# Score operands in two float32r parts (three products), two heads on TensorE's two row tiles

### What is the reference?

```python
# x: (4, 2048, 256), 16 heads of depth 16
x = x + causal_attention(layernorm(x), Wq, Wk, Wv, Wo)   # all keys before the query, bias -slope[h] * distance
x = x + feed_forward(layernorm(x), W_r, W_k, W_v, mu_r, mu_k)
x = x + band_attention(layernorm(x), Wq, bq, Wk, bk, Wv, bv)  # keys within 64 positions of the query
x = x + feed_forward(layernorm(x), W_r, W_k, W_v, mu_r, mu_k)

# in each attention, for each head h
scores = q @ k.T / 4 + bias         # contraction over 16 channels
out = softmax(scores) @ v
```

### What does the change do?

Queries and keys are split into two float32 parts, the first rounded to float32r, and three products of parts are kept. The 48 rows of products, the rows for position and the two for the maximum fit in 64 partitions. Heads h and h+2 of a group stand in partitions 0 to 63 and 64 to 127, and their matmuls follow one another, each on its own half of the array's rows. All score operands are float32 in memory and are read as float32r. The rows of constants are copied once from the inputs to a scratch tensor. In the causal attention a product row and a constant row alternate with a step of four; in the band attention they are contiguous. The middle step of the split (ScalarE) and the last (GpSimd) are gone.

```diff
-Q_PART = [0, 0, 1, 1, 0, 2]
-K_PART = [0, 1, 0, 1, 2, 0]
+PARTS = 2
+Q_PART = [0, 0, 1]
+K_PART = [0, 1, 0]
...
+PAIRS = H // 2
+SIDE = P // 2
+def side_of(head):
+    return head % HG // 2, head // HG * 2 + head % 2
...
-        cuts = [first + (end - first) * k // parts for k in range(parts + 1)]
-        for h in range(HG):
+        cuts = [first + (end - first) * k // parts // 2 * 2 for k in range(parts + 1)]
+        for r in range(2):
+            ... for k in range(parts) for h in (r, r + 2)]
...
-        q_local = sb("q_local", [FULL_ROWS, 2, H, QSEG], BF16)
-        k_local = sb("k_local", [FULL_ROWS, H, NK - FAR_PART], BF16)
+        q_local = sb("q_local", [P, 2, PAIRS, QSEG])
+        k_local = sb("k_local", [P, PAIRS, NK - FAR_PART])
...
+        def queries(s, h, first, width):
+            side, place = side_of(h)
+            rows = slice(SIDE * side, SIDE * (side + 1))
+            seg = q_extra[rows, 0] if s == EXTRA else q_local[rows, s]
+            return seg[:, place, first:first + width].bitcast(F32R)
...
             def fix_extra():
+                sp.wait_ge(fixed_kept, 32)
...
+            sp.dma_start(k_fixed, consts["k_fixed"]).then_inc(fixed_kept, 16)
+            sp.dma_start(q_fixed, consts["q_fixed"]).then_inc(fixed_kept, 16)
...
# scores of the causal attention
                 for a in range(2):
-                    h = 2 * pair + a
+                    h = g * HG + pair + 2 * a
...
-                    if unit.diagonal:
+                if unit.diagonal:
+                    for a in range(2):
                         mm = pe.matmul(pS[0:rows, pair, a, unit.lo:unit.lo + QW], identb[0:QW, 0:QW], mask_k[0:QW, 0:QW],
...
# scores of the band attention
-                for h in range(HG):
-                    pe.matmul(pS[:, at % 2, h, lo:hi], identb[:], mask_k[:, edge, lo:hi], start=True, stop=False)
-                    mm = pe.matmul(pS[:, at % 2, h, lo:hi], k_op[:, g * HG + h, j * P:(j + 1) * P],
-                                   q_op[:, g * HG + h, (j - 1) * P + lo:(j - 1) * P + hi], start=False, stop=True)
+                for side in range(2):
+                    pe.matmul(pS[:, at % 2, 2 * side:2 * side + 2, lo:hi], identb[:], mask_k[:, edge, lo:hi].rearrange(
+                        "p (a c) -> p a c", a=1).to_broadcast([P, 2, hi - lo]), start=True, stop=False)
+                for h in (0, 2, 1, 3):
+                    side, place = side_of(g * HG + h)
+                    of = slice(side * SIDE, side * SIDE + BAND_ROWS)
+                    mm = pe.matmul(pS[:, at % 2, h, lo:hi], k_op[of, place, j * P:(j + 1) * P].bitcast(F32R),
+                                   q_op[of, place, (j - 1) * P + lo:(j - 1) * P + hi].bitcast(F32R),
+                                   start=False, stop=h % 2 == 1)
...
-    q_parts = scratch("q_parts", [3, C, L + QSEG], BF16)
-    k_parts = scratch("k_parts", [3, C, NK], BF16)
+    q_parts = scratch("q_parts", [PARTS, C, L + QSEG])
+    k_parts = scratch("k_parts", [PARTS, C, NK])
+    q_fixed = scratch("q_fixed", [2, WINDOW_ROWS, PAIRS, QSEG])
+    k_fixed = scratch("k_fixed", [2 * FIXED, NK])
```

More of the change, by code:

```diff
@@ L20 @@
 F32 = mybir.dt.float32
+F32R = mybir.dt.float32r
 BF16 = mybir.dt.bfloat16
@@ L73, with max_rows, band_rows @@
 Q_CHUNKS = [(0, 2), (2, 3)]
[L74 to L77, removed]
-def product_rows(s):
-    return slice(s, NPROD, len(Q_PART))
+PAIRS = H // 2
+SIDE = P // 2
+SLOT = NPRODUCTS + 1
+FIXED = 16
+MAX_SLOT = FIXED - PARTS
+OWN = PARTS * len(Q_CHUNKS)
+OWN_FIRST = EXTRA * OWN
+WINDOW_ROWS = OWN_FIRST + FIXED
+BAND_ROWS = NPROD + PARTS
+def product_rows(s):
+    return slice(s, P, SLOT)
+FIXED_ROWS = slice(NPRODUCTS, P, SLOT)
+def max_rows(part):
+    return slice(SLOT * (MAX_SLOT + part) + NPRODUCTS, P, SIDE)
+def band_rows(s, side):
+    return slice(side * SIDE + s, side * SIDE + NPROD, NPRODUCTS)
+def side_of(head):
+    return head % HG // 2, head // HG * 2 + head % 2
 def size(chunk):
@@ L172, in project @@
     columns = max(size(ch) for ch in chunks)
-    rest = sb("rest", [P, 4, columns])
-    part_tiles = [sb("parts", [P, slots, 3, columns], BF16), *kept_parts]
+    part_tiles = [sb("parts", [P, slots, PARTS, columns]), *kept_parts]
     parts = [tile[:, i] for tile in part_tiles for i in range(tile.shape[1])]
@@ L225, in operand @@
     def operand(it):
-        ch, heads = chunks[it.chunk], slice(it.half * HALF_HEADS, (it.half + 1) * HALF_HEADS)
+        ch, places = chunks[it.chunk], slice(it.half * HALF_HEADS // 2, (it.half + 1) * HALF_HEADS // 2)
         if it.which == 0:
             first = ch.start - NK
-            return Q_PART, extra.queries[:, 0, heads, first:first + size(ch)]
-        return K_PART, extra.keys[:, heads, ch.start:ch.start + size(ch)]
+            return Q_PART, extra.queries[:, 0, places, first:first + size(ch)]
+        return K_PART, extra.keys[:, places, ch.start:ch.start + size(ch)]
     def sync(sp, loads_after):
@@ L281, in pool @@
     def pool(gp):
[L283 to L294, removed]
+        for c in range(2, len(chunks)):
+            norm(gp, c)
     def statistics(dve, c):
@@ L365, in high @@
             wait_past(act, parts_stored[it.n % slots], stored(it.n % slots, it.n))
-            out, source = parts[it.n % slots][:, 0, 0:cols], pQK[:, it.n % 4, 0:cols]
+            out, source = parts[it.n % slots][:, 0, 0:cols].bitcast(F32R), pQK[:, it.n % 4, 0:cols]
             if loaded:
@@ L371, in high @@
             op.then_inc(high_done, 1)
[L373 to L377, removed]
         copy_T(0)
         for c in range(len(chunks)):
[L381 to L385, removed]
+            for it in of_chunk[c]:
+                high(it)
             if c + 1 < len(chunks):
                 copy_T(c + 1)
-            mid(its[-1])
     def tensor(pe):
@@ L480, in pieces_of @@
         parts = -(-(end - first) // BANK)
-        cuts = [first + (end - first) * k // parts for k in range(parts + 1)]
-        for h in range(HG):
-            out += [Piece(n, h, i, cuts[k], cuts[k + 1] - cuts[k], k, s != EXTRA and k == parts - 1) for k in range(parts)]
+        cuts = [first + (end - first) * k // parts // 2 * 2 for k in range(parts + 1)]
+        for r in range(2):
+            out += [Piece(n, h, i, cuts[k], cuts[k + 1] - cuts[k], k, s != EXTRA and k == parts - 1)
+                    for k in range(parts) for h in (r, r + 2)]
     return out
@@ L635, in project_and_attend_full, with keys @@
         N_C, N_QK = 3, (1 + NPRODUCTS, 1 + 2 * NPRODUCTS)
-        SPLIT_STEPS = 5
+        SPLIT_STEPS = 2
         FILL_SPLIT = len(KEY_TILES) // 2
[L640 to L648, removed]
+        PLACES = [(0, HG // 2), (HG // 2, PAIRS)]
+        def queries(s, h, first, width):
[3 more added lines that the diff above has]
+            return seg[:, place, first:first + width].bitcast(F32R)
+        def keys(h, first, width):
+            side, place = side_of(h)
+            rows = slice(SIDE * side, SIDE * (side + 1))
+            of = (k_extra[rows, place, first:first + width] if first < FAR_PART else
+                  k_local[rows, place, first - FAR_PART:first - FAR_PART + width])
+            return of.bitcast(F32R)
         pS_banks = [pS[:, i // 2, i % 2] for i in range(4)]
@@ L710, in load_products, with fix_keys @@
                     if lo < hi:
-                        sp.dma_start(dst[:, lo:hi], by_depth[m, :, lo - m * HALF_HEADS:hi - m * HALF_HEADS]
+                        sp.dma_start(dst[:, lo:hi], by_place[m, :, lo - m * PAIRS // CH:hi - m * PAIRS // CH]
                                      ).then_inc(signal, 16)
[L714 to L717, removed]
+            def fix_keys(dst, first, end, lo, hi, signal):
+                sp.dma_start(dst[FIXED_ROWS, lo:hi], k_fixed[:, first:end].rearrange(
+                    "j (p t) -> j p t", p=1).to_broadcast([2 * FIXED, hi - lo, end - first])).then_inc(signal, 16)
@@ L718, in load_keys, with fix_queries @@
+            def fix_queries(dst, s, lo, hi, signal):
+                first = OWN_FIRST - s * OWN
+                sp.dma_start(dst[FIXED_ROWS, lo:hi], q_fixed[:, first:first + FIXED, lo:hi]).then_inc(signal, 16)
+            def load_keys(dst, first, end, places, signal):
+                fix_keys(dst, first, end, *places, signal)
                 for s in range(NPRODUCTS):
-                    load_products(dst[product_rows(s)], k_parts[K_PART[s], :, first:end], heads, signal)
-            def load_queries(dst, s, heads, signal):
-                lo, hi = heads
+                    load_products(dst[product_rows(s)], k_parts[K_PART[s], :, first:end], places, signal)
@@ L723, in load_queries @@
+            def load_queries(dst, s, places, signal):
                 cols = slice(s * QSEG, (s + 1) * QSEG)
[L724 to L727, removed]
+                fix_queries(dst, s, *places, signal)
+                for i in range(NPRODUCTS):
+                    load_products(dst[product_rows(i)], q_parts[Q_PART[i], :, cols], places, signal)
```

(92 more changed lines are left out.)

117 lines of the change are left out of this document (50 added, 67 removed).

### What does the profiler show before the change?

One profiled execution on the slowest core, in us unless ns is written; L12 is line 12 of the kernel. 1 busy time (PEld: TensorE's weight loads), 2 busy tenths in 40 slices (PEclk: granted clock), 3 DMA queues, 4 the chain that ended last, 5 costly groups with the idle time before them and its releaser, 6 DMA issues. The chain is left out here.

```text
span 633.3 us, 11662 instructions; the slowest of 8 cores (623.8 to 633.3 us)
## 1 busy us (share of the span) xinstructions
PE 545.4 (86%) x4250; PEld 320.3 (51%) x4250; DVE 423.3 (67%) x1606; ACT 289.6 (46%) x516; POOL 158.5 (25%) x238
## 2 busy tenths in 40 slices
PE   3799839999999999999999997888972498999697
PEld 2467514444544544544445544656641266666475
DVE  3675668999979889887577722454633769872751
ACT  1344104555666666666776673422530044445242
POOL 1354211011101222312224666223540000000233
PEclk9799958999999999999999997889995579999899
DMA  8479979970081000000000000000379471000001
GB/s 233 107 185 140 100 147 159 193 180 9 2 228 44 2 1 2 3 1 2 1 3 3 2 3 1 2 0 1 69 138 128 126 196 37 3 3 4 1 17 67
DMA packets 36347, 40.23 MB, mean 64 GB/s; under 512 B 11182, under 2 KB 30110, under 8 KB 36162
## 3 DMA queue, kind: packets, MB, share of 16 engines
q1 hardware_dynamic: 35138, 39.31, 29.8%
q0 software_dynamic: 1152, 0.17, 0.2%
HBM read 26.91 MB, written 9.12 MB: 57 GB/s over the span
## 5 line engine op out<-in xcount | busy, mean ns | idle before, releaser
L937 ACT ACTIVATE full_probs<-full_pS 128x464 f32<-128x464 f32 (+6 forms) x304 | 176.8, 627 | 121.4 <-PE full_pS L865 100.9
L951 DVE TENSOR_REDUCE full_maxes<-full_pM 116x1 f32<-116x444 f32 (+7 forms) x261 | 145.9, 591 | 22.9 <-PE full_pM L827 21.1
L827 PE MATMUL full_pM<-full_k_local,full_q_local 117*116 117x401 bf16 (+10 forms) x352 | 116.4, 349 | 2.1 <-DVE full_maxes L960 1.0
L881 PE MATMUL full_pO<-full_probs,v_far 128*17 128x232 f32 (+6 forms) x1216 | 100.2, 401 | 0.2
L865 PE MATMUL full_pS<-full_q_local,full_k_local 120*128 120x232 bf16 (+4 forms) x480 | 97.6, 281 | 3.0 <-ACT full_probs L937 2.3
L960 DVE CUSTOM_DVE_ANT_0 masked<-full_pM,mask_wide 116x380 bf16<-116x380 f32 (+9 forms) x160 | 83.0, 528 | 23.6 <-issue 23.1
L827 PEld LDWEIGHTS full_pM<-full_k_local,full_q_local 117*116 117x116 bf16 x352 | 43.0, 129 | 68.5 <-DVE full_maxes L960 30.4
L865 PEld LDWEIGHTS full_pS<-full_q_local,full_k_local 120*128 120x128 bf16 (+1 forms) x480 | 52.7, 117 | 26.0 <-ACT full_probs L937 13.3
L1350 DVE CUSTOM_DVE_ANT_0 band_masked<-band_pM,mask_q 128x256 bf16<-128x256 f32 (+1 forms) x138 | 48.8, 404 | 14.5 <-issue 13.6
L1339 ACT ACTIVATE band_probs<-band_pS 128x1024 f32<-128x1024 f32 (+2 forms) x40 | 37.5, 941 | 42.9 <-PE band_pS L1275 42.4
L1234 PE MATMUL band_pM<-band_k_op,band_q_op 96*128 96x256 bf16 (+1 forms) x138 | 28.3, 301 | 19.7 <-DMA band_k_op<-k_parts 19.1
(11 more groups left out here) (199 smaller groups left out, 836.0 us busy)
## 6 DMA issues: line engine op xcount, KB each, us to landing
band_q_op<-q_parts SPq DMA_DIRECT2D x18, 145.0 KB, 3.4
band_k_op<-k_parts SPq DMA_DIRECT2D x18, 145.0 KB, 3.4
full_k_local<-k_parts SPq DMA_DIRECT2D x12, 200.5 KB
full_k_local<-k_parts SPq DMA_DIRECT2D x6, 401.0 KB
proj_a_xt<-in_L_attn_a_x SPq DMA_DIRECT2D x4, 512.0 KB, 10.4
full_q_local<-q_parts SPq DMA_DIRECT2D x24, 72.5 KB
full_q_local<-q_parts SPq DMA_DIRECT2D x12, 145.0 KB
q_parts<-proj_b_parts SPq DMA_DIRECT2D x4, 348.0 KB, 7.0
```

What stands on the lines that cost most here:

```text
L827: pe.matmul(bank[0:QW, 0:p.width], queries(s, h, p.tile * QW, QW, rows), keys(h, p.key, p.width, rows), start=True, stop=True).then_inc(ri ...
L881: mm = pe.matmul(pO[VW * h:VW * h + D + 1, unit.lo:unit.width], v_sb[0:rows, unit.tile, g * HG + h], probs[0:rows, u % 2, h, unit.lo:unit. ...
L937: act.activation(probs[0:rows, u % 2, 2 * pair:2 * pair + 2, unit.lo:unit.width], pS[0:rows, pair, :, unit.lo:unit.width], ACT.Exp).then_i ...
L951: dve.reduce_max(out, bank[0:QW, 0:p.width], AX.X).then_inc(ring_read, 1)
```

### How fast was the old version?

| | |
|---|---|
| time, median of three runs | 637.43 us |
| profiled execution: span of the slowest core | 633.3 us (cores 623.8 to 633.3) |
| TensorE matmuls busy | 545.4 us, 86% of the span |
| VectorE busy | 423.3 us, 67% |
| ScalarE busy | 289.6 us, 46% |
| GpSimd busy | 158.5 us, 25% |
| pieces from the local keys, `full_pM`, 352 matmuls | 116.4 us busy |
| scores from the local keys, `full_pS`, 480 matmuls | 97.6 us busy |
| TensorE waiting for the band's keys to be loaded | 19.1 us in two waits |
| moved by DMA | 40.23 MB in 36347 packets |

### What was predicted before the run?

TensorE was taken as the bound, VectorE close behind. From 637 us, 24 and 5 (causal attention and its tail) and 4 (band) came off, transfers 0: 604, called 606 for weight loads less hidden; 8 in 10 between 582 and 655.

### Faster or slower?

Change in run time: +11.4%.

The changed kernel takes 710.48 us (median of four, 708.29 to 724.36) beside 637.58 us before: 1.114 times as long, interval 1.108 to 1.119. It is 73 us slower, where 606 us was forecast. The single run of 724.36 us was disturbed, and the ratio leaves such runs out.

The account below looks back on a forecast made before the run.

Parts of the forecast that it names:

- TensorE bounds the stage, VectorE close behind: Where the change acts: TensorE was taken as the bound, with one unit of causal attention at 1.30 us and VectorE nearly as busy.
- float32r streams like bf16: Score matmuls: assumed, with no float32r product in the profile rows, that float32r streams at the rate of bf16.
- the 0.65 us of scores and pieces becomes 0.33: Causal attention: two heads streaming side by side halve this part of a unit, which could then take 1.0 us, not 1.30.
- 24 us from VectorE's slack, 5 from the tail: Causal attention: 24 us saved as VectorE's idle time allows, two thirds counted for imperfect spreading; 5 more where few maxima remain.
- Transfers net 0: Transfers: half as many, larger packets but more bytes, and splitting loses two steps of three off the path; 0 net.
- The strongest way to slower: Causal attention: float32r at 0.89 ns a column, tiles overlapping partly, 0.65 us becomes about 0.9; 680 us, slower given chance 0.22.

### Why was the prediction wrong?

The main cause is TensorE's clock. In both kernels it falls to 1.2 GHz in the pauses ahead of the two attentions. Before the change it was back at 2.4 GHz some 5 us after the first scores. With operands on 64 rows it stayed low over 106 us of scores of the extra keys and 103 us of the band, though TensorE worked without a pause. With the clock up the two parts take 80 us (with the causal matmuls over all 128 rows) and 83 us (after a burst of full-height matmuls) instead of 106.3 and 121.6, so by these runs the clock costs some 65 of the 75 us by which the slowest core's span grew. With both in one kernel, which gives up the two tiles in the causal attention, it took 667.37 us, 43 less than the changed kernel and still 3.5% more than the kernel before.

What in the change keeps the clock down is narrowed to the 64-row matmuls and not further. It is not the type: with bf16 in place of float32r on the same tiles the clock was low for 23 to 93 us of the extra keys' scores, against some 5 before the change, and with float32r over 128 rows it was back within 3 to 6 us. Two variants overlap nothing and have the same columns and type: with all score matmuls on the lower 64 rows the clock was at 0.50 for the whole causal attention (965.21 us in all), with 128 rows it came back. But the first also changes between 64-row and taller matmuls all the time, 361 times in 400 us, and the second never does, so fewer active rows and these changes are not told apart.

Point by point:

- **TensorE bounds the stage, VectorE close behind.** Right.
- **float32r streams like bf16.** Nearly right for one stream: on one row tile at 1.2 GHz, 348 columns took 0.29 us, a column a cycle. Over 128 rows at 2.4 GHz, one after another, the scores and pieces between the products with the values took 79.9 us against 71.5 in bf16 before.
- **"the 0.65 us of scores and pieces becomes 0.33".** This step failed, with the tiles overlapping in part. Of the stretches between two products with the values in the scores of the local keys, the 64 that hold scores and pieces alone went from 71.5 to 64.8 us, a tenth less and not half. A pair of scores of 232 columns took 0.22 us on the two tiles, no less than one after another (0.20 before), while four scores of 348 columns with two pieces of 496 took 0.74 to 0.89 us instead of 1.11. With bf16 on the same tiles the pair took 0.11 us and the stretches 58.5. The Trainium skill, "TensorE: Matmul & The Clock Gate", in its part on packing small matmuls, lets tiles on different row groups run concurrently, a start some 4 ns apart, in the time of about one. Here the starts are 3 to 4 ns apart in both types, and a pair of 232 columns takes the time of one with bf16 only.
- **The mask was not in the sum.** The bf16 products that add the mask on the diagonal read 116 rows, and going from 64-row matmuls to them and back costs time: 0.24 us from the first of two mask products to the next piece, with float32r and with bf16 alike, against 0.08 us where all matmuls use 128 rows. The stretches with the mask went from 42.2 to 56.6 us, 14.4 us that outweigh the 6.7 saved. This is most of why the scores of the local keys took 220 us at the full clock instead of 209.8.
- **24 us from VectorE's slack, 5 from the tail.** Mis-sized even where pairs overlapped wholly. With bf16 on the two tiles the scores of the local keys took 207.7 us against 209.8: 13.0 us were gained between the products with the values, 8.6 lost to the mask and 2.9 to longer waits. Where pieces are dense VectorE is full (9.58 of 10 us), and a unit's shortest time was taken for the time of all.
- **The clock was not in the sum.** This is the term that costs most. The rows that the prediction used all had 0.91 to 1.00, and it was carried over to a kernel whose matmuls are different. The kernel before already showed the danger: 0.50 over the stretches where the scores are about to begin. The same page of the Trainium skill, in its part on the clock gate, has the gate follow how busy TensorE has been lately. Here "busy" in the profile was 102.97 of 103 us at the lower clock, so the busy time of the profile is not what brings it back.
- **Transfers net 0.** About right by chance: the first tile of x lands 8.4 us later, behind the constants' copies, and the first score is 6.4 late. The wait for the band's keys fell from 19.1 to 12.5 us, and the stretch that holds it by 13.7. The packets were a third fewer (24438 for 36347) and not half as many.
- **The strongest way to slower** had float32r at half the rate and tiles that overlap partly: 680 us. The direction came and the partial overlap too, but the cost did not come from there: the local part grew by 10 us at full clock, by the mask, and the causal attention was to grow by a fifth of 220.

Open: the scores of the local keys use the same two-tile matmuls, with more changes between 64 rows and more (381 in 220 us, against 82 in 106 over the extra keys), and there the clock came back on every core. It did not always stay: it fell again for 7 us on the slowest core and for 17 on another. Nor is it known why a burst over all rows held on seven of eight cores in the band and on none in the causal attention, or why a pair of float32r scores overlaps less than a pair in bf16.

### What carries over to other kernels?

Packing two small contractions on row tiles leaves half of the array's rows out of each matmul: look at the granted clock of the stage, and at the stretch before it, and price the case that it starts at the lower clock and stays there. Count how often the kernel goes from the small tiles to taller matmuls and back, and price each change from a trace. Before counting on two tiles, measure a whole unit of work in the type at hand: one pair in the timeline may show no gain where the unit has one. And take a gain on one engine of a ring only as far as a run with that engine faster shows it: here pairs that overlapped wholly were worth 2 us of 210.

### What did the runs show of the hardware?

- With all score matmuls on 64 rows TensorE was busy without a pause for 419 us and stayed at 1.2 GHz; with 128 rows and the same columns it went back to 2.4 GHz within 3 to 6 us. The first kernel also changes between 64-row and taller matmuls, the second does not.
- Two float32r row tiles at 2.4 GHz: 2x232 columns of scores 0.22 us, no gain over one after another; four scores of 348 columns and two pieces of 496 together 0.74 to 0.89 us against 1.25 to 1.29 over 128 rows. At 1.2 GHz the scores of the extra keys took 106.3 us on two tiles and 129.2 on one. A bf16 pair of 2x232 took 0.11 us at 2.4 GHz.
- From the first of two 116-row mask products to a 64-row matmul behind them 0.24 us, in float32r and bf16 alike; to a 128-row matmul 0.08 us.
- The cores of one execution part ways: over the extra keys the clock came back at 128 us on one core and not before 198 us on the seven others; with the like in the band their ends lay between 656.3 and 708.3 us.
